# One 512-column scan of VectorE cut into two of 256 columns, on both sides of the 1024-column scan

## The diff under test

In a pooled step the third tile's scan becomes two scans of 256 columns. The first stands where the whole one stood and counts on a new semaphore that nobody waits for; the second stands behind the scan of tiles 0 and 1 and counts on `scanned`. The decay at each window's edge is zero, so the halves are independent of each other. Everything else is as before.

```diff
+        half_scanned = sem("half_scanned")
...
+                half = lambda i: slice(i * (T // 2), (i + 1) * (T // 2))
...
                 if pooled:
                     dve.wait_ge(driven_pool, pooled_no(c, s) + 1)
-                    scan_of(hs[:, slot, 2, :], decay_c[:, :], drive_c[:, pooled_no(c, s) % 2, :], scanned)
+                    scan_of(hs[:, slot, 2, half(0)], decay_c[:, half(0)], drive_c[:, pooled_no(c, s) % 2, half(0)], half_scanned)
                     dve.wait_ge(driven, at(c, NS, s + 1))
                 else:
                     dve.wait_ge(driven_ab, driven_no(c, s) + 1)
                 scan_of(flat(hs[:, slot, 0:2, :]), flat(decay[:, k // 2, s % RING, 0:2, :]), flat(drive[:, 0:2, :]), scanned_ab)
-                if not pooled:
+                if pooled:
+                    scan_of(hs[:, slot, 2, half(1)], decay_c[:, half(1)], drive_c[:, pooled_no(c, s) % 2, half(1)], scanned)
+                else:
                     dve.wait_ge(driven, at(c, NS, s + 1))
                     scan_of(hs[:, slot, 2, :], decay[:, k // 2, s % RING, 2, :], drive[:, 2, :], scanned)
```

## What the kernel has to compute

```python
def step(h, inp):                       # over the 64 places of a window, 64 windows per image
    u_l, d_l, B_l, C_l = inp
    dA = jnp.exp(d_l[..., None] * A)
    h = h * dA + (d_l * u_l)[..., None] * B_l[:, :, None, :]
    y = jnp.einsum('bkdn,bkn->bkd', h, C_l)
    return (h, y)
...
# K = 4 directions, DN = 192 channels, N = 16 states; L = 64
# around it: norm, silu, in_proj, 3x3 depthwise conv, x_proj, softplus;
# layer norm, gate and out_proj behind it; then a sparse 25x25 conv and
# two layers of attention without softmax and a quantised feed-forward
```

## Baseline

| what | us |
|---|---|
| median of 3 runs | 1512.19 (1510.74 to 1512.72) |
| the profiled execution | 1509.6 |
| its span, slowest core | 1507.1 (all cores 1501.9 to 1507.1) |
| DVE busy | 1308.0 (87%) |
| POOL busy | 1249.5 (83%) |
| PE busy | 1219.8 (81%) |
| ACT busy | 947.2 (63%) |
| one chunk, 612 to 766 us: DVE / POOL / ACT busy of 154.00 | 151.82 / 148.69 / 106.63 |

### Profiler output for the unedited kernel

How to read it: one execution, slowest core, us unless ns; L and a number is a source line. 1 busy time by engine, 2 the same in 40 slices (tenths; PEclk the granted TensorE clock), 3 DMA queues, 4 the chain that set the end, 5 groups by cost and what they waited for, 6 DMA issues and landing times. The chain is left out here.

```text
span 1507.0 us, 14215 instructions; the slowest of 8 cores (1501.9 to 1507.1 us)
## 1 busy us (share of the span) xinstructions
PE 1219.8 (81%) x4078; PEld 368.1 (24%) x4078; DVE 1308.0 (87%) x1063; ACT 947.2 (63%) x1338; POOL 1249.5 (83%) x554
## 2 busy tenths in 40 slices
PE   3699998888887898888888888878887887745986
PEld 1222222222221222222222222222222222212342
DVE  2279999999999999999999999999999999713464
ACT  3477677667666756675678566857785554214574
POOL 3189899999998999899999999999989999612252
PEclk9779999989999989999999999999999899856998
DMA  6456667765666656665666665656645565110000
GB/s 168 103 113 146 134 128 141 142 138 127 135 150 137 132 120 142 141 140 119 147 138 135 125 145 135 138 121 133 150 123 138 131 154 113 40 35 25 1 1 21
DMA packets 93259, 177.15 MB, mean 118 GB/s; under 512 B 19737, under 2 KB 21117, under 8 KB 93054
## 3 DMA queue, kind: packets, MB, share of 16 engines
q1 hardware_dynamic: 93182, 176.26, 53.3%
HBM read 121.14 MB, written 4.65 MB: 83 GB/s over the span
## 5 line engine op out<-in xcount | busy, mean ns | idle before, releaser
L997 POOL TENSOR_TENSOR hs<-hs,c_all 128x1536 f32<-128x1536 f32 x256 | 879.3, 3441 | 97.7 <-DVE hs L921 89.2
L921 DVE TENSOR_TENSOR_SCAN hs<-decay,drive 128x1024 f32<-128x1024 f32 (+1 forms) x352 | 687.3, 1975 | 0.0
L736 ACT ACTIVATE decay<-dd,a_neg 128x504 f32<-128x504 f32 x608 | 395.7, 706 | 261.4 <-DVE hs L921 248.5
L914 DVE TENSOR_TENSOR drive<-dd,b_bank 128x1024 f32<-128x1024 f32 (+1 forms) x352 | 370.0, 1076 | 33.5 <-DMA dd<-stage 8.4
L555 PE MATMUL y_a<-hs,fold 128*64 128x512 f32 x1024 | 301.2, 657 | 15.2 <-POOL hs L997 13.8
L526 PE MATMUL y_a<-zeros 128*128 128x512 bf16 x912 | 244.4, 407 | 0.0
L1012 POOL TENSOR_TENSOR drive_c<-dd,b_all 128x512 f32<-128x512 f32 x160 | 203.2, 1270 | 4.5 <-issue 3.7
L921 DVE TENSOR_TENSOR_SCAN hs<-second,drive_c 128x512 f32<-128x512 f32 x160 | 194.4, 1215 | 1.2 <-POOL drive_c L1012 1.0
L736 ACT ACTIVATE second<-dd,a_neg 128x504 f32<-128x504 f32 x160 | 107.7, 673 | 59.8 <-DVE hs L921 59.6
L555 PE MATMUL y_b<-hs,fold 128*64 128x512 f32 x512 | 137.5, 617 | 0.0
L598 PE MATMUL work<-pad,w_tap 97*128 97x512 f32 x270 | 132.4, 620 | 4.9 <-POOL pad L1021 4.9
(11 more groups left out here) (202 smaller groups left out, 1131.6 us busy)
## 6 DMA issues: line engine op xcount, KB each, us to landing
c_all<-crow_scratch SPq DMA_DIRECT2D x512, 128.0 KB, 3.9
dd<-stage SPq DMA_DIRECT2D x192, 256.0 KB, 5.6
b_all<-crow_scratch SPq DMA_DIRECT2D x320, 128.0 KB, 4.1
ysq<-crow_scratch SPq DMA_DIRECT2D x42, 64.0 KB
crow_scratch<-proj SPq DMA_DIRECT2D x8, 256.0 KB, 2.1
image<-in_x SPq DMA_DIRECT2D x4, 384.0 KB, 7.1
act_scratch<-hs SPq DMA_DIRECT2D x1, 1536.0 KB, 8.1
hact<-act_scratch SPq DMA_DIRECT2D x8, 192.0 KB, 3.2
```

What stands on the lines that cost most here:

```text
L736: i = act.activation(dst[:, :, lo:hi], src[:, :, lo:hi], ACT.Exp, scale=a_neg[:, k, t, n:n + 1])
L914: dve.tensor_tensor(drive[:, tiles, :], dd[:, place_no(c, k) % PLACES, tiles, 1, :], b_bank[:, :].rearrange("p (o t) -> p o t", o=1).broad ...
L921: dve.tensor_tensor_scan(dst, dec, drv, 0.0, ALU.mult, ALU.add).then_inc(done, 1)
L997: pool.tensor_tensor(r, r, c_all[:, at(c, NS, s) % CRING, :].rearrange("p (o t) -> p o t", o=1).broadcast_to([128, TILES, T]), ALU.mult).t ...
```

## Forecast, written ahead of the run

VectorE was taken to bound the eight chunks. From 1512.2 us, 19 us gained in the pooled steps and 14 us lost to ScalarE stalls made about 1507; forecast 1507.5 us, 8 in 10 between 1500 and 1515.

## On the chip

Change in run time: -0.41%.

The changed kernel took 1504.10 us (median of 20 runs, lowest 1501.20), the kernel before in 20 runs beside them 1511.41 us (lowest 1508.17). The ratio is 0.9959 with a 95% interval of 0.9941 to 0.9976: 6.2 us (1511.41 x 0.0041) to 7.3 us (the medians) faster.

The account below looks back on a forecast made before the run.

Parts of the forecast that it names:

- What bounds the chunks: In the eight chunks VectorE is the limit, busy 151.82 of 154.00 us, as long as ScalarE and GpSimd keep up.
- The gain per step: In pooled steps, about 0.2 us of the wide scan's drain hidden, less 0.08: net 0.12 us, 160 steps, 19 us.
- The second fixed part: Cutting the third tile's scan in two costs a second fixed instruction cost of 0.08 us per pooled step.
- ScalarE's chain: Step 24's third Exp moves 2.25 us later, gapless work follows to step 27's third decay: 2 us stall, 7 chunks, 14 us.
- I expect GpSimd to absorb that: GpSimd, busy 148.69 of 154.00 us, gets an extra wait at steps 5 and 12, expected to cost nothing.
- The other side's case: At 88 pairs the spare 0.25 us is missing, or GpSimd falls behind: near 1533 us, half 1520; slower 0.14.

## Afterwards

### Why the prediction was right, and which of its steps were not

The change made the kernel 6 to 7 us faster, at 0.9959 of its time (0.9941 to 0.9976). The main cause: VectorE, which sets the pace in the eight chunks, needs 4.47 us instead of 4.63 for each of 160 pooled steps, about 25 us, because behind the wide scan there now stands a scan that doesn't wait for it and starts 2.18 us after it, where the next drive came 2.36 to 2.39 us after it; and 15 to 21 us of that go again in waits of VectorE's, for ScalarE's third decay (7.2 to 12.1 us by core) and for the drive made by GpSimd (3.2 to 14.1 us). In the mean of the cores the waits grew by 18 us and the span fell by 7.1.

- **What bounds the chunks**, VectorE as long as the two others keep up, was named rightly. With most of ScalarE's stall and part of GpSimd's work taken away the kernel took 1491.46 us against 1510.25.
- **The gain per step was sized too small.** The forecast said 0.12 us a step, 19 us; it was 0.16 us, 25 us. The instruction behind the wide scan, which doesn't wait for it any more, starts 0.18 us sooner (2.18 us after its start instead of 2.36), about the 0.2 forecast. The second fixed part was put at 0.08 us and costs 0.05 (0.60 + 0.58 against 1.13 us), and the drive itself, no longer directly behind the wide scan, goes from 1.14 to 1.11 us (1.11 us in the kernel before too where a scan it doesn't wait for stands ahead of it, 659.47 to 660.58). With the cut alone, both halves ahead of the wide scan, the kernel took 1516.48 us, 0.48% more than before (0.11 to 0.85%): the fixed part without the gain. With the whole scan behind the wide one it took 1530.05 us: the scan that waits for the drive then stood directly behind it, 1.33 us after its start instead of the 1.14 of the scan that stood there before.
- **ScalarE's chain** was seen rightly: the third decay of step 24 moved by 2.2 us, with 17 us of work without a gap behind it. The forecast was one stall of 2 us, at step 27; it came as 0.41 us at step 26 and 1.51 at step 27, together 1.92. That it holds in all 7 chunks was wrong: where GpSimd made VectorE wait first at step 26, ScalarE had the time to catch up (0.28 us left at step 27 in one chunk), so that 14 us were forecast and 7.2 to 12.1 came. The late wait put alone into the uncut kernel, at that one step, took 1520.29 us, 0.82% more (0.47 to 1.16%), with 9.5 us of such waits in the trace.
- **"I expect GpSimd to absorb that" failed**, though not where the forecast looked. At steps 5 and 12, the ones with the new wait, VectorE never waited for GpSimd. But from step 20 to step 30 GpSimd, busy 148.69 of a chunk's 154.00 us, has a list without a gap for some 40 us, which doesn't get shorter when VectorE does. In 24 of 64 chunks a load of B that took 8.9 to 12.9 us held its drive for step 23 up by 1.5 to 5.2 us, and the list behind it couldn't make that up: in one such chunk the drives for steps 26 and 30 came 1.65 and 1.70 us late. In the 40 others VectorE didn't wait for GpSimd. Giving step 24's decay a PSUM bank of its own, so that ScalarE doesn't wait there, brought only 1502.97 us against 1511.55: the waits for ScalarE fell to 1.6 to 4.4 us, and those for GpSimd were 8.3 to 13.7 us. With 3.8 us a chunk less work for GpSimd on top (it leaves out most of a subtraction that makes B's low part, 2.12 us twice a chunk, 0.21 us each instead) the kernel took 1491.46 us.
- **The other side's case**, that no time would be left between ScalarE's Exp and the scan that needs it where two pooled steps follow each other, didn't come. The forecast gave 0.25 us to spare; its own terms make 0.32 (1.04 less 0.03 and 0.69), and the trace has 0.32: at step 24 the Exp was done at 648.18 and the scan began on time at 648.50. All of VectorE's waits for ScalarE's third decay stand at steps 26 and 27.

So the time fell inside the range with errors that partly cancel: 6 us of gain too few and 2 to 7 us too much for ScalarE on one side, GpSimd's 3.2 to 14.1 us left out on the other. That the forecast of 1507.5 us lay within 3.4 us of the 1504.10 measured is in part luck.

What the traces show of the drain: in both kernels each scan and drive counts on a semaphore, and what differs is whether the next instruction waits for the one directly ahead of it. In the kernel before, the drive that waits for the wide scan starts 0.10 to 0.13 us after the scan's end (654.42 against 652.06 + 2.26, 649.79 against 647.40 + 2.26); in the changed one, the half scan that doesn't wait for it starts 0.08 us before its end (651.28 against 649.10 + 2.26).

What isn't settled: why one of the two loads of B for step 23 takes 8.9 to 12.9 us in those chunks, where the other of the pair landed after 3.6 us in the chunk looked at. No run issued it earlier, so what the late load costs by itself was not measured; the core on which GpSimd stood longest before this drive, 15.3 us in total, is the one with the most waits for it, 14.1 us, and the two on which it stood shortest, 6.9 us, have the fewest, 3.2 and 5.2 us.

### What to carry to other kernels

Where a trace shows that an instruction starts later for waiting for the one directly ahead (here 2.36 to 2.39 us after the wide scan's start against 2.18 us), try an independent piece between the two; if the same piece is also needed behind the instruction ahead (with nothing there the wide scan came 1.33 us after the drive), cut it and count the second fixed part (here 0.05 us against 0.18 and 0.03 gained). Then look at who waits for the piece that moved back: ScalarE, busy 63% of the span, was without a gap for 17.04 us just there, and one wait at one step of each chunk cost 9.5 us. And GpSimd, busy 148.69 us of a chunk's 154.00, didn't make up for a late load in 24 chunks of 64: compare such an engine's gapless list with the new time of the stretch it serves, and ask what the list waits for at its start.

### What the runs showed that I had not expected

A VectorE scan of 256 columns with one operand in PSUM took 0.67 us, with GpSimd at work. With both operands in SBUF it took 0.66 us while GpSimd was idle, but 1.50 to 10.05 us with GpSimd at work beside it: eleven of sixteen on the slowest core, 3.9 us on average over the sixteen. GpSimd slowed less: of two pieces that take 1.26 to 1.28 us otherwise, one that began before the end of such a scan and ran on past it took 1.66 us, and one that lay within a scan of 8.97 us took 1.26. The cores differed by it: 34.7 us for these scans on a core with a span of 1509.0 us, 62.4 on the one with 1535.5. Over all eight cores the 22 of these scans beside which GpSimd was idle took 0.66 us each, the 106 others 0.88 to 11.08, and none with its decay in PSUM took over 0.69. Moving the decay of this one step from PSUM to a free place in SBUF was therefore no neutral edit in this experiment.
